# Paired-bank maxima and weighted sums in one PSUM bank, in two stages, in a fused attention and feed-forward kernel

## The diff under test

- **Maxima.** The ring of three banks becomes two pairs, banks 2 and 3, and 4 and 5. Neighbouring slots of the same tile and width form one operation: TensorE fills both banks and signals once, VectorE reduces both in one instruction, and TensorE takes a pair again when it is reduced. A head has 12 operations instead of 22 (10 of two banks, 2 of one).
- **Weighted sums.** They live in one bank, 6. Columns 0 to 511 are summed at slots 10, 19 and 22, VectorE multiplies them by the mask at slot 23, and then columns 512 to 707 are summed in the same bank at slots 25 and 27, and multiplied at slot 27. The high sums wait for the first multiply. ScalarE's waits before it overwrites a tile of exponentials are told apart accordingly.
- **Slots.** Several of the steps of projections, feed-forward and normalisation move by one to four slots.

```diff
--- before.py
+++ after.py
@@ -141,17 +141,28 @@
 assert UNITS == len(UNITS_M) == 22
 SLOTS = HEADS * UNITS
 
-PV_AT = (10, 18, 25, 27)
-PIECES = ((PV_AT[0], 0, 0, BANK),
-          (PV_AT[0], 0, BANK, SEQ),
-          (PV_AT[1], 1, P, BANK),
-          (PV_AT[1], 1, BANK, SEQ),
-          (PV_AT[2], 2, 256, BANK),
-          (PV_AT[2], 2, BANK, SEQ),
-          (PV_AT[2], 3, 3 * P, BANK),
-          (PV_AT[2], 3, BANK, SEQ),
-          (PV_AT[3], 4, BANK, SEQ),
-          (PV_AT[3], 5, 5 * P, SEQ))
+
+MAX_OPS = []
+for _u, _x in enumerate(UNITS_M):
+    if MAX_OPS and len(MAX_OPS[-1]) == 1 and UNITS_M[MAX_OPS[-1][0]][:3] == _x[:3]:
+        MAX_OPS[-1].append(_u)
+    else:
+        MAX_OPS.append([_u])
+OPS = HEADS * len(MAX_OPS)
+MAX_PLACE = {_u: (_k, _n, _n == len(_op) - 1) for _k, _op in enumerate(MAX_OPS) for _n, _u in enumerate(_op)}
+
+LOW_AT, HIGH_AT = (10, 19, 22), (25, 27)
+LOW_TILES = BANK // P
+PIECES = ((LOW_AT[0], 0, 0, BANK),
+          (LOW_AT[1], 1, P, BANK),
+          (LOW_AT[2], 2, 2 * P, BANK),
+          (LOW_AT[2], 3, 3 * P, BANK),
+          (HIGH_AT[0], 0, BANK, SEQ),
+          (HIGH_AT[0], 1, BANK, SEQ),
+          (HIGH_AT[0], 2, BANK, SEQ),
+          (HIGH_AT[0], 3, BANK, SEQ),
+          (HIGH_AT[1], 4, BANK, SEQ),
+          (HIGH_AT[1], 5, 5 * P, SEQ))
 LAST_UNIT = [max(u for u, x in enumerate(UNITS_S) if x[0] == j) for j in range(TILES)]
 
 Q_PARTS, K_PARTS = (1, 1, 2, 2, 1, 3), (1, 2, 1, 2, 3, 1)
@@ -159,7 +170,7 @@
 KDIM = PARTS * D
 MROWS = 3
 
-MASK_LAG, OT_AT, SEL_AT = 1, 27, 35
+MASK_LAG, OT_AT, SEL_AT = 1, (23, 27), 35
 
 
 
@@ -357,7 +368,7 @@
 
             return ((0, width // 2), (width // 2, width))
 
-        S_BANKS, M_BANKS, PV_BANK, MISC = (0, 1), (2, 3, 4), 5, 7
+        S_BANKS, M_PAIRS, PV_BANK, MISC = (0, 1), (2, 4), 6, 7
 
         def ring_bank(banks, p, slot):
 
@@ -376,17 +387,17 @@
             return isinstance(it, int) and it == 1
 
         PROJ_HALF = (2, 0, 1)
-        OUT_LAG, NORM_LAG = 0, 9
-        A_AT = (2, 3, 5, 6, 9, 10)
+        OUT_LAG, NORM_LAG = 0, 8
+        A_AT = (1, 3, 5, 6, 9, 10)
         RELU_LAG, REST_LAG, CAST_LAG = 0, 2, 8
 
-        PROJ_AT = (22, 31, 38, 45, 65, 74)
-        V_AT, TURN_AT, RESID_AT = (3, 7), (16, 19), 20
-        DEN_AT, MIX_AT, Y_AT = 17, 31, 35
-        FX_AT, FC1_AT, FC2_AT, Z_AT = 50, 52, 60, 63
-        FO_AT, FG_AT = 77, 82
-        MAX0_AT, MAX1_AT = 67, 9
-        SPLIT0_AT, SPLIT1_AT = 50, 6
+        PROJ_AT = (22, 31, 41, 44, 65, 74)
+        V_AT, TURN_AT, RESID_AT = (3, 11), (16, 18), 19
+        DEN_AT, MIX_AT, Y_AT = 16, 31, 38
+        FX_AT, FC1_AT, FC2_AT, Z_AT = 52, 55, 61, 63
+        FO_AT, FG_AT = 76, 83
+        MAX0_AT, MAX1_AT = 68, 9
+        SPLIT0_AT, SPLIT1_AT = 46, 6
         CLEARS, WIDE_CLEARS, FIRST_CLEARS = 11, 2, 6
 
         def known_first_heads(b):
@@ -664,8 +675,11 @@
                     r = rows(j)
                     act.wait_ge(S("scores"), count + 1)
 
-                    if UNITS_S[u - 1][0] != j or u == 0:
-                        at_least(act, "summed", (it * HEADS + n - 1) * TILES + j + 1)
+                    if u == 0 or UNITS_S[u - 1][0:2] != (j, lo):
+                        if lo < BANK:
+                            at_least(act, "low_summed", (it * HEADS + n - 1) * LOW_TILES + j + 1)
+                        else:
+                            at_least(act, "summed", (it * HEADS + n - 1) * TILES + j + 1)
                     act.activation(PT[j][0:r, e0:e0 + ne, lo - j * P:lo - j * P + w],
                                    PS[0:r, ring_bank(S_BANKS, p, slot), 0:ne * w].rearrange("p (e w) -> p e w", e=ne),
                                    ACT.Exp).then_inc(S("exped"), 1)
@@ -842,29 +856,43 @@
                 def maximum(b, slot):
 
                     n, u = divmod(slot, UNITS)
-                    i, lo, w, e0, ne = UNITS_M[u]
+                    k, place, last = MAX_PLACE[u]
+                    if not last:
+                        return
+                    i, lo, w, e0, ne = UNITS_M[u - place]
                     r = query_tile(i)[1]
-                    heads = slice(n * EXPERTS + e0, n * EXPERTS + e0 + ne)
+                    op, banks = n * len(MAX_OPS) + k, place + 1
+                    heads = slice(n * EXPERTS + e0, n * EXPERTS + e0 + banks * ne)
                     dst = NM[0:r, i, heads] if lo == 0 else NP[0:r, i - (TILES - 2), heads]
-                    dve.wait_ge(S("max_scores"), b * SLOTS + slot + 1)
-                    if slot % (SLOTS // 2) == 0:
-                        at_least(dve, "max_rest", 2 * (b - 1) + slot // (SLOTS // 2) + 1)
-                    dve.tensor_reduce(dst, PS[0:r, ring_bank(M_BANKS, 1 - p, slot), 0:ne * w].rearrange("p (e w) -> p e w", e=ne), AX.X, ALU.max,
-                                      negate=True).then_inc(S("maxed"), 1)
+                    at = M_PAIRS[op % 2]
+                    dve.wait_ge(S("max_scores"), b * OPS + op + 1)
+                    if op % (OPS // 2) == 0:
+                        at_least(dve, "max_rest", 2 * (b - 1) + op // (OPS // 2) + 1)
+                    if ne == 1:
+                        src = PS[0:r, at:at + banks, 0:w]
+                    elif banks == 1:
+                        src = PS[0:r, at, 0:ne * w].rearrange("p (e w) -> p e w", e=ne)
+                    else:
+                        src = PS[0:r, at:at + banks, 0:ne * w].rearrange("p a (e w) -> p a e w", e=ne)
+                        dst = dst.rearrange("p (a e) -> p a e", e=ne)
+                    dve.tensor_reduce(dst, src, AX.X, ALU.max, negate=True).then_inc(S("maxed"), 1)
 
                 def whole_maxima(b, half):
 
                     h8 = slice(half * 8, half * 8 + 8)
-                    dve.wait_ge(S("maxed"), b * SLOTS + (half + 1) * SLOTS // 2)
+                    dve.wait_ge(S("maxed"), b * OPS + (half + 1) * OPS // 2)
                     stage(dve.tensor_tensor(NM[:, TILES - 2:TILES, h8], NM[:, TILES - 2:TILES, h8], NP[:, :, h8], ALU.min), "max_whole")
 
-                def sums(b, n, q):
-
-                    dve.wait_ge(S("summed"), (b * HEADS + n + 1) * TILES)
-                    dve.wait_ge(S("pads_in"), 16 * EXPERTS * (b + 1))
-                    at_least(dve, "raw_psum", b * HEADS + n)
-                    stage(dve.tensor_tensor(OT[:, 0:SEQ], PS[:, PV_BANK:PV_BANK + 2, :].rearrange("p a w -> p (a w)")[:, 0:SEQ],
-                                            MT[q][:, n, :], ALU.mult), "ot")
+                def sums(b, n, q, part):
+
+                    if part == 0:
+                        dve.wait_ge(S("low_summed"), (b * HEADS + n + 1) * LOW_TILES)
+                        dve.wait_ge(S("pads_in"), 16 * EXPERTS * (b + 1))
+                        at_least(dve, "raw_psum", b * HEADS + n)
+                        stage(dve.tensor_tensor(OT[:, 0:BANK], PS[:, PV_BANK, :], MT[q][:, n, 0:BANK], ALU.mult), "ot_low")
+                    else:
+                        dve.wait_ge(S("summed"), (b * HEADS + n + 1) * TILES)
+                        stage(dve.tensor_tensor(OT[:, BANK:SEQ], PS[:, PV_BANK, 0:SEQ - BANK], MT[q][:, n, BANK:SEQ], ALU.mult), "ot")
 
                 def inner_norm(name, b, slot, at, src, v, gain, bias, dst):
 
@@ -901,11 +929,13 @@
                             whole_maxima(it + 1, 0)
                     if C and slot == 0:
                         whole_maxima(it, 1)
-                    if D1 and slot == OT_AT + 3 * UNITS - SLOTS:
-                        sums(it - 1, HEADS - 1, 1 - p)
-                    for n in range(HEADS - 1):
-                        if C and slot == OT_AT + n * UNITS:
-                            sums(it, n, p)
+                    for n in range(-1, HEADS):
+                        for part in range(2):
+                            if slot == n * UNITS + OT_AT[part]:
+                                if n >= 0 and C:
+                                    sums(it, n, p, part)
+                                if n < 0 and D1:
+                                    sums(it - 1, HEADS - 1, 1 - p, part)
                     if A:
                         b = it + 2
                         h = H[:, bass.ds(b, 1), :, :].rearrange("p o t e -> p (o t) e")
@@ -1184,9 +1214,12 @@
                     if slot % (SLOTS // 2) == 0:
                         pe.wait_ge(S(f"q_in{n // 2}"), 16 * PARTS * (b + 1))
                         pe.wait_ge(S(f"k_in{n // 2}"), 16 * PARTS * (b + 1))
-                    at_least(pe, "maxed", bank_left(M_BANKS, b, q, slot))
+                    k, place, last = MAX_PLACE[u]
+                    op = n * len(MAX_OPS) + k
+                    if place == 0:
+                        at_least(pe, "maxed", b * OPS + op - 1)
                     diagonal = lo + w == TAIL + i * P
-                    bank = PS[0:r, ring_bank(M_BANKS, q, slot), 0:ne * w]
+                    bank = PS[0:r, M_PAIRS[op % 2] + place, 0:ne * w]
                     for e in range(ne):
```

(28 more changed lines are left out.)

## What the kernel has to compute

```python
sx = jnp.einsum('bsh,ndh->bnsd', x, hl_w) + hl_b[None, :, None, :]
pad = sx == 0
q = jnp.einsum('bnsd,neod->bneso', sx, wq)
k = jnp.einsum('bnsd,nod->bnso', sx, wk)
v = jnp.einsum('bnsd,nod->bnso', sx, wv)
scores = jnp.einsum('bnesd,bntd->bnest', q, k) * d ** 0.5 + causal
att = jax.nn.softmax(scores, axis=-1)
qkv = jnp.einsum('bnest,bntd->bnesd', att, v)
qkv = jnp.where(pad[:, :, None], 0.0, qkv)
...
mixed = jnp.einsum('bnsed,bnse->bnsd', out.reshape(b, nh, s, ne, d), gs)
hn = layernorm(mixed + resid, ln_g, ln_b)
...
hx = jax.nn.relu(jnp.where(pm, 0.0, fx @ fc1_w.T + fc1_b))
hx = jnp.where(pm, 0.0, hx @ fc2_w.T + fc2_b)
hx = layernorm(hx + fx, fnorm_g, fnorm_b)
fg = jax.nn.softmax(hx.reshape(b, s, h) @ fgate_w.T, axis=-1)
```

## The kernel as it stood

| | |
|---|---|
| time, median of 3 | 1475.87 us (1475.08 to 1475.94) |
| the profiled execution, its time and its span | 1478.75 us, 1476.9 us |
| granted clock of TensorE, mean | 0.97 |
| busy: TensorE, its weight loads | 1330.8 us (90%), 787.7 us (53%) |
| busy: VectorE, ScalarE, GpSimd | 1206.0, 925.6, 748.0 us |

### Profiler output for the unedited kernel

The page is one execution under the profiler, slowest core; times in us unless marked ns, Lnnn a source line. Parts: engine busy times, 40 slices in busy tenths (PEclk is TensorE's granted clock), DMA queues, the critical chain, the costliest instruction groups (busy, mean ns, idle before and its releaser), DMA issues.

```text
span 1476.9 us, 32155 instructions
## 1 busy us (share of the span) xinstructions
PE 1330.8 (90%) x12106; PEld 787.7 (53%) x12170; DVE 1206.0 (82%) x2375; ACT 925.6 (63%) x2023; POOL 748.0 (51%) x968
## 2 busy tenths in 40 slices
PE   5998579999999999999999999999999999999761
PEld 4886335555555555555555555555545555555331
DVE  6774598788989898989898998989898989888333
ACT  2544137766766677767676767676667767666740
POOL 4543224355555646565645465556565555543542
PEclk8999799999999999999999999999999999999985
DMA  6200651503333333333333333241414233330000
GB/s 237 94 34 2 78 68 21 65 12 45 44 39 49 40 49 39 49 39 49 40 49 39 50 37 51 28 56 21 58 20 56 27 51 37 40 49 2 7 6 5
DMA packets 59634, 65.85 MB, mean 45 GB/s; under 512 B 20312, under 2 KB 58200, under 8 KB 58456
## 3 DMA queue, kind: packets, MB, share of 16 engines
q1 hardware_dynamic: 59048, 62.59, 28.7%
q10 hardware_dynamic: 432, 1.20, 0.2%
HBM read 13.38 MB, written 2.90 MB: 11 GB/s over the span
## 4 chain that ended last, share of the span: by engine, by line
PE 65%; DVE 20%; ACT 6%; issue 4%; POOL 3%; DMA 1%; SPq 0%; POOLq 0%; ACTq 0%; DVEq 0%
PE PS L1214 16%; PE PS L1176 14%; PE PS L1191 12%; DVE NM L852 10%; PE PS L1226 4%; ACT PT L669 3%; PE PS L1194 3%; POOL S L602 2%; PE PS L1304 2%; PE PS L1312 2%; DVE NP L852 1%; PE PS L1357 1%; DVE S L875 1%; DVE YC L878 1%; PE PS L1334 1%
## 5 line engine op out<-in xcount | busy, mean ns | idle before, releaser
L669 ACT ACTIVATE PT<-PS 128x392 f32<-128x392 f32 (+3 forms) x1408 | 685.6, 522 | 239.0 <-PE PS L1176 230.3
L852 DVE TENSOR_REDUCE NM<-PS 128x1 f32<-128x452 f32 (+4 forms) x1216 | 677.9, 587 | 88.2 <-PE PS L1194 48.6
L1191 PE MATMUL PS<-KA,QA 125*128 125x452 bf16 (+5 forms) x2048 | 488.0, 290 | 42.4 <-DVE NM L852 16.1
L1176 PE MATMUL PS<-QA,KA 128*128 128x392 bf16 (+3 forms) x1344 | 459.4, 344 | 38.8 <-ACT PT L669 38.1
L519 POOL TENSOR_SCALAR_AFFINE_SELECT PT<-PT 128x512 f32<-128x512 f32 (+1 forms) x384 | 252.8, 668 | 254.8 <-ACT PT L669 251.8
L1214 PE MATMUL PS<-PT,VA 128*32 128x196 f32 (+4 forms) x5120 | 304.9, 365 | 0.6 <-POOL PT L519 0.6
L1191 PEld LDWEIGHTS PS<-KA,QA 125*128 125x128 bf16 (+1 forms) x2048 | 187.2, 100 | 158.1 <-DVE NM L852 61.3
L1176 PEld LDWEIGHTS PS<-QA,KA 128*128 128x128 bf16 (+1 forms) x1408 | 142.6, 102 | 216.4 <-ACT PT L669 120.5
L1194 PE MATMUL PS<-MASKB,IDB 128*128 128x128 bf16 (+3 forms) x896 | 226.0, 252 | 0.0
L1214 PEld LDWEIGHTS PS<-PT,VA 128*32 128x32 f32 x5120 | 137.1, 109 | 148.1 <-issue 118.9
L602 POOL TENSOR_TENSOR S<-S,NEG_HALF 128x24 f32<-128x24 f32 x32 | 136.9, 4279 | 2.7
(11 more groups left out here) (204 smaller groups left out, 1454.8 us busy)
## 6 DMA issues: line engine op xcount, KB each, us to landing
QA<-Q SPq DMA_DIRECT2D x192, 177.0 KB, 6.4
X<-in_x SPq DMA_DIRECT2D x8, 1176.0 KB, 7.0
KA<-K SPq DMA_DIRECT2D x128, 44.2 KB, 6.8
KA<-K2B SPq DMA_DIRECT2D x64, 44.2 KB, 6.9
MT<-MK SPq DMA_DIRECT2D x64, 44.2 KB, 4.4
out<-OUT SPq DMA_DIRECT2D x16, 160.0 KB
H<-in_txt SPq DMA_DIRECT2D x8, 256.0 KB, 7.5
QA<-NT SPq DMA_DIRECT2D x32, 33.2 KB
```

What stands on the lines that cost most here:

```text
L669: act.activation(PT[j][0:r, e0:e0 + ne, lo - j * P:lo - j * P + w], PS[0:r, ring_bank(S_BANKS, p, slot), 0:ne * w].rearrange("p (e w) -> p ...
L852: dve.tensor_reduce(dst, PS[0:r, ring_bank(M_BANKS, 1 - p, slot), 0:ne * w].rearrange("p (e w) -> p e w", e=ne), AX.X, ALU.max, negate=Tru ...
L1176: pe.matmul(PS[0:r, ring_bank(S_BANKS, p, slot), 0:ne * w], KA[p][:, n, j * P:j * P + r], QA[p][:, h0:h0 + ne, lo:lo + w], start=True, sto ...
L1191: mm = pe.matmul(bank[:, e * w:(e + 1) * w], QA[q][0:P - MROWS, n * EXPERTS + e0 + e, s0:s0 + r], KA[q][0:P - MROWS, n, lo:lo + w], start= ...
```

## Expected

The prediction took TensorE and VectorE to hold each other, neither alone the bound. 18 us off the chain, 5 more from delays passed on less and 3 back made about 20 us less: 1456 us, within 1428 to 1484 us.

## On the chip

Change in run time: +2.6%.

The changed kernel takes 1514.34 us, median of four runs (1513.08 to 1514.87), against 1475.9 us in the same sessions. The ratio is 1.0255 (95% interval 1.024 to 1.027): 38 us slower. Its profiled execution has a span of 1512.6 us.

What follows compares the result with a forecast made beforehand.

Steps and rivals of the forecast that it cites:

- products, columns and exponentials stay the same in number and width: Whole kernel: matrix products, their columns and the exponentials were taken as unchanged in number and width, while VectorE changes.
- The fixed part of a reduction: VectorE's maxima: about 0.14 us fixed per reduction, 640 of them saved, about 89 us.
- VectorE's 80 us: VectorE's total busy time was to fall by about 80 us, from fewer reductions and more multiplies.
- The split multiply: VectorE's multiply of the weighted sums becomes two: 64 more fixed parts, about 9 us added.
- The gain of 18 us on the chain: Maxima on the chain of waits: they carry about 160 us of it and lose 11%, about 18 us.
- 5 beside it: Beyond the maxima on the chain: 5 us more saved because VectorE's delays are passed on less.
- 3 given back: Hand-over of maxima banks between TensorE and VectorE: pairs release banks in coarser steps, costing 3 us.
- The rival: TensorE waits at single-bank operations and for the low half's multiply: about 40 us lost, 1492 us; chance of slower 0.26.

## Review

### Why the prediction was wrong

The forecast was 1456 us, faster, within 1428 to 1484 us; the change made the kernel 38 us slower, 1514.34 us.

**The main cause: work put where the in-order engines could not take it.** With maxima one bank at a time in the old ring of three, the changed kernel took 1505.42 us against 1476.34 us, so 29 of the 38 us come from the staged sums together with the moved slots. The other 9 us are the pairs (1505.42 to 1514.34 us). The staged sums alone, under the old slots, cost 60 us (1535.47 us); the same order of sums in two banks costs 50 us (1526.47 us); and the kernel before with nothing but the low sums of tiles 2 and 3 moved from slot 25 to slot 22 costs 42 us (1518.12 us). In that last kernel TensorE waits at slot 44 of each iteration for the mask of tile 3, which GpSimd cannot begin while its 4.17 us power runs: slots 44 and 45 take 4.56 us in place of 1.70 us. That is 2.86 us more, where the whole iteration of 88 slots grows by 2.79 us, so in sum this wait is the loss. In the changed kernel the normalisation with that power begins three slots later, and little of the wait is left: between 400 and 1400 us the sums' weight loads wait 3.6 us and their products 6.0 us for GpSimd, against 27.9 and 21.6 us with the staged sums alone. But slots 44 and 45 still take 3.06 us and slots 0 to 3 take 5.46 us in place of 4.50 us. With single banks in the ring of three, the changed kernel without its pairs, these two stretches take 1.36 and 1.16 us more an iteration than before, and all other slots together 0.55 us less. Of slots 0 to 3 the steps are known under the old slots alone: 4.50 us before, 4.74 with two tiles' low sums moved to the first slot, 5.36 with the whole order of the staged sums in two banks, and 5.70 with one bank, where the high sums wait for the multiply of the low half. The timeline of the changed kernel at slot 44:

```profile
885.52 0.86 PE L1250 MATMUL PS<-PT,VA 128*32 128x256 f32 x16
...
886.31 0.86 PE L1339 MATMUL PS<-XFT,WQ 128*128 128x354 f32 x2
...
887.21 0.45 ACT L732 COPY QR<-PS 128x354 f32<-128x354 f32 x1 [1.23 <-PE PS L1339]
...
888.20 0.97 DVE L878 TENSOR_REDUCE NM<-PS 128x4 f32<-128x784 f32 x1 [1.01 <-PE PS L1227]
```

The low sums of two tiles and a projection (moved from slot 45 to 44) stand back to back between two slots' scores, 1.65 us in all. ScalarE runs out of work in them (idle 1.23 us), and VectorE right behind them (idle 1.01 us, until its next pair is full). That the sum of both, and not something else, makes up the whole extra of slots 44 and 45 was read from the trace and not tested by itself.

**Step that failed first: the order was left out of the sum.** The prediction said that products, columns and exponentials stay the same in number and width, and from there priced VectorE and the hand-over of its banks alone. The first half holds. But with the same products, some 0.9 us of them a head moved by three slots, the kernel before took 42 us more. The sum had no term for the new order and the moved slots, which cost 29 of the 38 us; the check that was missing is what each moved product waits for at its new slot, and what the engine behind it then lacks.

**The fixed part of a reduction was mis-sized.** The prediction took it as 0.14 us from the slope over 324, 452 and 512 elements (482, 620 and 681 ns), 640 times, 89 us. The durations of single reductions do give that. The Trainium skill, "VectorE: DVE Perf Modes", section "The TRN2 errata — SBUF-src ops pay a fixed extra latency per instruction", gives 120 + elements cycles at 0.96 GHz for an operation that reads PSUM, by an estimate from it 125 ns and 1.04 ns an element. The durations lie some 20 ns above that (681 ns measured, 658 ns by the estimate, for 512 elements). But queued reductions overlap. Before, two of 512 elements, 681 ns each by their mean, stand in the trace so:

```profile
862.49 1.28 DVE L852 TENSOR_REDUCE NM<-PS 128x1 f32<-128x512 f32 x2
```

They take 1.28 us and not 1.36; in the whole trace a reduction queued behind another starts typically 80 ns before the end of the one ahead (median 83 ns, 627 pairs). Only some 60 ns are there to be saved, 38 us for 640. Measured: with each pair of banks reduced by two instructions VectorE is busy for 1236.9 us, and with one instruction for 1194.8 us, 42 us less. Between the kernels before and after, the reductions occupy 738.8 us of VectorE before and 705.1 us after, 34 us less, with time that an instruction shares with the one ahead of it counted once, for the one ahead.

**Where the rest of VectorE's 80 us went.** The split multiply added about 5 us by the same count. About 19 us went to other operations that became longer: the three steps of the inner normalisations that subtract the mean, scale, and apply the gain went from 15.5, 23.5 and 17.1 us to 20.1, 29.5 and 25.2 us, with the same shapes and counts. The scaling of 384 elements takes 558 ns in the changed kernel when GpSimd is idle (2 of 32) and 991 ns when GpSimd is busy all through it (15 of 32). Over 960 ns were 16 of the 32 before and 30 of the 32 after. The Trainium skill, "GPSIMD Engine Reference", section "1. Specifications", says that GpSimd shares its SBUF interfaces with VectorE, with contention where VectorE has two SBUF inputs; the trace agrees for this operation, which has two. But a busy GpSimd is not enough for it: the step that applies the gain, of the same shape and also with two, took 541 to 549 ns in 26 of 32 cases before, with GpSimd busy all through them. What decides is not shown.

**The gain of 18 us on the chain, 5 beside it, 3 given back: the hand-over was mis-sized.** The prediction took 18 us off the chain of waits and 5 us more from delays passed on less, and gave 3 us back for banks released in coarser steps. The saving in instruction time is real: the same pairs reduced by two instructions took 1536.82 us, so one instruction for both banks is worth 22 us. But the hand-over by pairs costs 31 us (1505.42 us with single banks in a ring of three, 1536.82 us with pairs reduced in two instructions), not 3, and 39 us against the same four banks used one at a time (1497.44 us). A pair is signalled only when its second bank is full and released only when both are read. Between 400 and 1400 us TensorE waits 84 us for maxima in the changed kernel against 40 us with single banks in the ring of three; its waits for the exponentials fall in turn, from 145 to 104 us. With the saving of 22 us set against it, 9 us of loss remain. The loss concentrates where VectorE is late. This is the chain of the changed kernel around the second normalisation (start, duration, what):

```profile
909.13 4.19 POOL S L613
913.35 0.97 DVE YC L912
914.32 0.74 DVE NM L878
915.06 0.98 DVE YC L915
916.07 0.88 DVE FO L918
916.94 1.02 DVE NM L878
918.01 0.36 PE PS L1224
```

VectorE waits for GpSimd's power, then works off three steps of the normalisation and two maxima, and TensorE waits for the pair to be free. Slots 74 to 77, where this falls, take 5.54 us an iteration with pairs, 4.41 us with single banks in a ring of three, 4.08 us in a ring of four, and 4.38 us in the kernel before.

**The rival named two real costs and missed the larger one.** It was that TensorE waits some 0.4 us for the pair at both single-bank operations of a head, 128 places, and for the low half's multiply before the high sums, about 40 us and 1492 us in all. (That sum is loose: 128 waits of 0.4 us are 51 us by themselves, and 40 us on top of the forecast are 1496 us.) The shared bank's cost is there, about 9 us of 60 in the staged sums alone, and the pairs cost 9 us net; both together are less than half of the loss of 38 us. The pairs' waits are in part where it put them: of some 72 us that the weight loads waited for maxima between 400 and 1400 us, 29 us fall at the operation behind a single bank, and 18 us at slot 75 alone, which is no such place.

**The moved slots.** Their worth depends on the order of the sums: 54 us lost under the old order of sums (1529.71 us), 22 us gained under the new one with pairs (1536.89 to 1514.34 us), 30 us gained with single banks in the ring of three (1535.47 to 1505.42 us). Under the old order the loss falls mainly in slots 46 to 65, 70 to 87 and 4 to 21, with 1.54, 1.29 and 1.04 us more an iteration; what waits for what there was not followed up.

Left open: how the 29 us of order and slots divide over single moves, and whether other slots would make one bank for the sums pay. Neither was tried. With the slots as moved, no run separates the order of the sums from their shared bank.

### What to carry to other kernels

In a pipeline where all engines run in order, a product that keeps its length but changes its slot can cost more than the instructions saved elsewhere give: look at each moved product's last releaser at its new place, and at which long instruction of another engine stands ahead of that releaser. Price the merging of instructions by start-to-start time in a queue, not by the duration of one, and set against it that a merged buffer is handed over later and freed later. Slots that gain under one order can lose under another (22 us gained, 54 us lost here), so compare an order only with slots fitted to it.

### What the runs showed of the hardware

- A reduction from PSUM on VectorE that is queued behind another starts typically 80 ns before the recorded end of the one ahead (median 83 ns), so that more than half of its 0.14 us fixed part is hidden.
- A VectorE product of two SBUF operands with 384 elements (the scaling) took 557 to 560 ns with GpSimd idle, and 974 ns (before) or 991 ns (after) in the mean with GpSimd busy throughout. The next such product (the gain) mostly took 541 to 549 ns before, although GpSimd was busy throughout.
- GpSimd's power function over 128x24 elements takes 4.17 to 4.19 us in the chains and timelines shown, longer than four slots of 0.88 us, and everything queued on GpSimd waits for it.
